# A decoder layer on one core: the opening by batch and query tile, and the output weights' scales in small pieces

**Trace summary.** One profiled execution on the slowest core, in us unless ns is written; L12 is line 12 of the kernel. 1 busy time (PEld: TensorE's weight loads), 2 busy tenths in 40 slices (PEclk: granted clock), 3 DMA queues, 4 the chain that ended last, 5 costly groups with the idle time before them and its releaser, 6 DMA issues.

```text
span 310.9 us, 6246 instructions
## 1 busy us (share of the span) xinstructions
PE 276.9 (89%) x2176; PEld 175.6 (56%) x2176; DVE 233.6 (75%) x646; ACT 183.8 (59%) x325; POOL 178.7 (57%) x276
## 2 busy tenths in 40 slices
PE   7989879879898876699998999999999889999990
PEld 7679634433453432256555655666666666565880
DVE  2767377989757896986569977889899964773646
ACT  3236446867964689456347698777776654367010
POOL 8000077865995099886254988999998664320000
PEclk9979955997999999979999999999999999999997
DMA  7939951669930007600000019400000000010001
GB/s 235 364 108 117 130 59 39 90 90 203 125 70 2 0 12 124 71 2 1 3 0 2 0 31 132 46 1 2 3 0 2 1 2 0 8 38 26 0 1 67
DMA packets 15457, 17.16 MB, mean 55 GB/s; under 512 B 2112, under 2 KB 11456, under 8 KB 15424
## 3 DMA queue, kind: packets, MB, share of 16 engines
q1 hardware_dynamic: 14464, 16.29, 29.3%
q10 hardware_dynamic: 960, 0.46, 0.5%
HBM read 7.05 MB, written 1.05 MB: 26 GB/s over the span
## 4 chain that ended last, share of the span: by engine, by line
PE 67%; DVE 16%; ACT 9%; DMA 3%; issue 3%; SPq 0%; POOL 0%; DVEq 0%; ACTq 0%
PE PT L1183 18%; PE PO L1199 14%; PE PA L1138 8%; DMA SM<-in_wq_T 3%; PE PT L1097 3%; DVE mx L915 3%; PE PA L1141 3%; PE PT L1171 3%; ACT PTs L656 3%; PE PS L1237 3%; DVE SM L911 2%; PE PS L1241 2%; PE PS L1269 2%; ACT QA L668 2%; PE PT L1207 2%
## 5 line engine op out<-in xcount | busy, mean ns | idle before, releaser
L656 ACT ACTIVATE PTs<-PT 128x512 f32<-128x512 f32 x192 | 110.6, 597 | 47.1 <-PE PT L1183 34.3
L596 POOL TENSOR_SCALAR SM<-SM,mx 128x512 f32<-128x512 f32 x128 | 97.0, 769 | 40.3 <-DVE mx L911 39.3
L911 DVE CUSTOM_DVE_ANT_0 SM<-PA,maskq 128x512 f32<-128x512 f32 x128 | 84.8, 685 | 19.3 <-PE PA L1138 19.1
L1183 PE MATMUL PT<-ident,SM 128*128 128x128 f32 x512 | 78.4, 278 | 2.1 <-ACT PTs L656 1.7
L1183 PEld LDWEIGHTS PT<-ident,SM 128*128 128x128 f32 x512 | 59.5, 141 | 26.2 <-issue 10.6
L1199 PE MATMUL PO<-PTs,V 128*32 128x256 f32 x768 | 53.5, 396 | 3.6 <-ACT QA L668 3.3
L1138 PE MATMUL PA<-KA,QA 96*128 96x512 bf16 x128 | 49.2, 390 | 5.6 <-DVE mx L911 5.3
L915 DVE TENSOR_REDUCE mx<-PA 128x2 f32<-128x512 f32 x64 | 41.1, 682 | 15.4 <-PE PA L1141 14.7
L1199 PEld LDWEIGHTS PO<-PTs,V 128*32 128x32 f32 x768 | 20.9, 111 | 25.4 <-issue 10.3
L532 POOL CAST SM<-mx 128x8 bf16<-128x8 f32 x16 | 5.3, 332 | 49.0 <-DVE mx L915 49.0
L1141 PE MATMUL PA<-KA,QA 96*128 96x256 bf16 x128 | 26.8, 304 | 3.7 <-DVE mx L915 3.5
(11 more groups left out here) (173 smaller groups left out, 381.2 us busy)
## 6 DMA issues: line engine op xcount, KB each, us to landing
QA<-parts SPq DMA_DIRECT2D x12, 192.0 KB, 6.4
QA<-x SPq DMA_DIRECT2D x12, 128.0 KB, 4.6
KA<-SM SPq DMA_DIRECT2D x6, 256.0 KB, 12.3
xT<-in_x_T SPq DMA_DIRECT2D x1, 1024.0 KB, 7.3
SM<-in_wq_T SPq DMA_DIRECT2D x1, 1024.0 KB, 10.6
SM<-in_wo_T SPq DMA_DIRECT2D x1, 1024.0 KB, 14.5
x<-in_x_tok SPq DMA_DIRECT2D x1, 1024.0 KB, 7.0
out<-O SPq DMA_DIRECT2D x4, 256.0 KB, 2.0
```

What stands on the lines that cost most here:

```text
L596: nc.gpsimd.tensor_scalar(row, row, -1.0, mx[:, u % MX_RING, n:n + 1], ALU.mult, ALU.add).then_inc(sub_done, 1)
L656: nc.scalar.activation(PTs[:, c % PT_RING, j * 512:(j + 1) * 512], PT[:, (2 * c + j) % T_RING, :], ACT.Exp, scale=-1.0 if layer(u) else 1. ...
L911: vec.tensor_tensor_reduce(SM[:, u % SM_RING, n, :], PA[:, f % A_RING, :], maskq[:, n % QT, :], 1.0, LOWEST, ALU.add, ALU.max, mx[:, u % M ...
L1183: last = nc.tensor.transpose(PT[:, n % T_RING, (i % 4) * P:(i % 4 + 1) * P], SM[:, u % SM_RING, i, k * P:(k + 1) * P], ident[:])
```

**Starting point.**

| what | value |
|---|---|
| median of 3 runs | 312.63 us |
| profiled execution | 312.67 us, span 310.9 us |
| mean granted TensorE clock | 0.954 |
| busy PE, DVE, ACT, POOL | 276.9, 233.6, 183.8, 178.7 us |
| ACT exponential L656, one 128x512 | 597 ns |
| ACT rows L668, one | 585 ns |
| DVE maxima L915, one 128x512 | 682 ns |
| DMA x (1024 KB), issue to landing | 7.3 us |
| DMA QA from the parts, issue to landing | 6.4 us |
| first transposed scores of unit 0 (L1171) | at 41.93 us |

**Reference program.**

```python
def bitnet_linear(x, weight, scale_param):
    s = jnp.maximum(jnp.mean(jnp.abs(weight), axis=1), 1e-08)
    y = jnp.einsum('bsi,oi->bso', x, jnp.sign(weight / s[:, None]))
    return jnp.nan_to_num(y * (s * scale_param)[None, None, :], nan=0.0, posinf=1e6, neginf=-1e6)

# x: (2, 256, 512); 32 query heads, 8 key/value heads, head size 16
x = _layernorm(x + _L0_attn_ref(x, ...))        # q, k, v, o by bitnet_linear; 256 keys
x = _layernorm(x + _L0_xattn_ref(x, ctx, ctx, 0, mask))   # 512 keys, no projections
x = _layernorm(x + _L0_ffn_ref(x, ...))         # 4-bit table weights, 512x512, and a bias
```

**Patch.** It loads x by batch and the query weights as a first tile of 128 columns and the rest; computes K of batch 0, then Q tile 0 of batch 0, then K of batch 1; gives the first K and Q their own range flag; sends the first Q tile from ScalarE's queue; puts V and half of batch 1's Q behind the first scores (V in units 0, the last two Q tiles of batch 1 in eight pieces of one product each in units 2 and 3, unloaded in unit 4). The absolute values of the output weights are taken in two halves in units 1 and 2, summed in smaller pieces on GpSimd, and the scales are computed in steps at later chunks, with a flag of their own. The steps of VectorE's side work have a new pace, the clamps of the table weights begin one unit later, and the dummy products at the start fall from 28 to 17. The core of the diff:

```diff
-Q_STEPS = 11
-FIRST_LEAF = 7
-POOL_UNITS = range(FIRST_LEAF, L1 - 2)
+EARLY_STEPS = {2: 1, 3: 2, 4: 1, 5: 2, 6: 1, 7: 2, 8: 1, 9: 1, 10: 2, 11: 1, 12: 2, 13: 2, 14: 1}
+FIRST_LEAF = 8
+POOL_UNITS = range(FIRST_LEAF, L1 - 1)
-WARM = (28, 28)
+WARM = (17, 18)
...
-            dma_tile(sp, xT[:], x_T.rearrange("(t p) n -> p t n", p=P), ld_x)
-            dma_tile(sp, wq_raw, wq_T.rearrange("(t p) n -> p t n", p=P), ld_wq)
+            dma_tile(sp, xT[:, :, 0:S], x_rows[:, :, 0:S], ld_x[0])
+            dma_tile(sp, wq_raw[:, :, 0:P], wq_rows[:, :, 0:P], ld_wq_first)
+            dma_tile(sp, xT[:, :, S:N], x_rows[:, :, S:N], ld_x[1])
+            dma_tile(sp, wq_raw[:, :, P:D], wq_rows[:, :, P:D], ld_wq_rest)
...
+            unload_k(0)
+            act.wait_ge(ld_wq_rest, 16)
+            nc.scalar.activation(wqT[:, :, P:D], wq_raw[:, :, P:D], ACT.Sign).then_inc(signs, 1)
+            unload_q(0, 0, 2)
+            unload_k(1)
+            send_q(act, 0)
+            act.wait_ge(ld_wo, 16)
+            link(nc.scalar.activation(woT[:], wo_raw, ACT.Sign))
+            unload_q(0, 1, 4)
+            unload_q(0, 2, 6)
+            unload_q(0, 3, 6)
+            unload_q(1, 0, 8)
+            unload_q(1, 1, 8)
...
+                    if u in (1, 2) and k == 0:
+                        part = wo_raw[:, (u - 1) * DT // 2:u * DT // 2]
+                        nc.scalar.activation(part, part, ACT.Abs).then_inc(signs, 1)
+                    if u == 4:
+                        unload_q(1, 2 + k, 4 + B * DT)
...
             def output_scales():
-                dve.wait_ge(sums_ready, 3)
-                link(scale(PS[:], vo_scales[:, KV:KV + D], 1.0, so))
-                link(vec.tensor_reduce(all_s, so, AX.X, ALU.add, apply_absolute_value=True))
+                dve.wait_ge(sums_ready, 4)
+                yield from step(vec.tensor_scalar(so, PS[:], 1.0 / D, 1e-8, ALU.mult, ALU.max))
+                vec.tensor_tensor(so, so, vo_scales[:, KV:KV + D], ALU.mult).then_inc(scales, 1)
+                yield
+                dve.wait_ge(scales, 4)
+                yield from step(vec.tensor_reduce(all_s, so, AX.X, ALU.add, apply_absolute_value=True))
...
+            for i in range(fills(0)):
+                maxima(0, i)
+            finish(split_q(2))
+            for i in range(fills(1)):
+                maxima(1, i)
+            values(0)
...
+            def later(c):
+                n = c - 2 * 4
+                if 0 <= n < 2 * DT:
+                    if n == 0:
+                        pe.wait_ge(v_out, NT)
+                    project_q(1, 2 + n // DT, (n % DT,))
+
             pe.wait_ge(signs, 1)
+            project_k(0)
+            sums(PM[:, DT:DT + 1], abs_kv[:, 0:KV], 1, 1)
+            sums(PM[:, P:P + KV], abs_kv[:, KV:2 * KV], KV, 1).then_inc(sums_ready, 1)
+            pe.wait_ge(scales, 1)
+            sums(PM[:, 0:1], abs_q[:, 0:P], 1, 2)
+            mm(PM[:, B_COL:B_COL + 4], ones[:], bound[:, 0:4], start=True, stop=True).then_inc(sums_ready, 1)
+            pe.wait_ge(signs, 2)
+            project_q(0, 0)
+            project_k(1)
+            pe.wait_ge(signs, 3)
+            pe.wait_ge(q_out, 2)
+            for o in range(1, DT):
+                project_q(0, o)
+            pe.wait_ge(scales, 2)
+            for o in range(1, DT):
+                sums(PM[:, o:o + 1], abs_q[:, o * P:(o + 1) * P], 1, 3)
+            mm(PM[:, B_COL + 4:B_COL + 6], ones[:], bound[:, 4:6], start=True, stop=True).then_inc(sums_ready, 1)
+            project_q(1, 0)
+            project_q(1, 1)
...
             for i in range(fills(0)):
                 scores(0, i)
-            for i in range(fills(1)):
+            for t in range(QT):
+                project_v(t)
+            for i in range(fills(1) - 1):
                 scores(1, i)
             turn_maxima(0)
+            scores(1, fills(1) - 1)
...
-                    if u == 3 and k == 0:
-                        pe.wait_ge(q_out, 1 + B * DT)
-                        pe.wait_ge(wo_sums, 1)
+                    if u == 5 and k == 0:
+                        pe.wait_ge(q_out, 2 + B * DT)
+                        pe.wait_ge(wo_sums, D // S)
                         mm(PS[:], ones[:], abs_o, start=True, stop=True).then_inc(sums_ready, 1)
```

More of the change, by code:

```diff
@@ L206, in table_pace @@
         clamp_pace[at] = clamp_pace.get(at, 0) + 1
-    pace, done, began = {}, -Q_STEPS, {}
+    pace, done, began = {}, 0, {}
     for u in range(UNITS):
@@ L212, in table_pace @@
             busy = u in (G + 1, G + 2, G + 3) and k == 0 or layer(u) and k == 3
-            pace[c] = 0
-            if busy or done == len(merges):
+            pace[c] = EARLY_STEPS.get(c, 0)
+            if busy or done == len(merges) or c <= max(EARLY_STEPS):
                 continue
[L216 to L221, removed]
+            whole = sum(step[0] == "leaf" for step in steps[:merges[done]])
+            at, half = slots[whole - 1]
+            if (u, k) < (at + 1, 0) if not half else (u, k) < (at + 1, 1):
+                continue
+            began[done + 1] = c
             pace[c] = 1
@@ L386, in kernel_body @@
         ld_planes = sem("ld_planes")
-        ld_x = sem("ld_x")
-        ld_wq = sem("ld_wq")
+        ld_x = [sem(f"ld_x{b}") for b in range(B)]
+        ld_wq_first = sem("ld_wq_first")
+        ld_wq_rest = sem("ld_wq_rest")
+        ld_scl = sem("ld_scl")
         ld_wkv = sem("ld_wkv")
@@ L421, in kernel_body @@
         qa_ready = [sem(f"qa_ready{n}") for n in range(len(Q_SENDS))]
-        ka1_ready = sem("ka1_ready")
+        ka1_ready = [sem(f"ka1_ready{b}") for b in range(B)]
         ka2_ready = sem("ka2_ready")
@@ L447, in dma_tile, with send_q @@
             eng.dma_start(dst, src).then_inc(s, 16)
+        def send_q(eng, n):
+            b, o0, o1 = Q_SENDS[n]
+            eng.wait_ge(q_split, 2 + n + (n >= K_LATE))
+            for s in range(SLOTS):
+                dma_tile(eng, QA[s * HD:(s + 1) * HD, b, :, o0:o1, :], q_parts[b][:, Q_PART[s], o0:o1, :], qa_ready[n])
         @block.sync
@@ L463, in send_k @@
                 for s in range(SLOTS):
[L464 to L471, removed]
-            sp.wait_ge(q_split, 1)
-            send_k(KA1, k_parts, ka1_ready)
-            for n in range(len(Q_SENDS)):
-                send_q(n)
+                    dma_tile(sp, ka[s * HD:(s + 1) * HD], source[:, K_PART[s]], ready)
+            sp.wait_ge(q_split, 1)
+            send_k(KA1[:, :, 0:S], k_parts[:, :, 0:S], ka1_ready[0])
+            for n in range(1, len(Q_SENDS)):
+                if n == K_LATE:
+                    sp.wait_ge(q_split, 2 + K_LATE)
+                    send_k(KA1[:, :, S:N], k_parts[:, :, S:N], ka1_ready[1])
+                send_q(sp, n)
             sp.wait_ge(qa_ready[-1], 16 * SLOTS)
@@ L480, in _ @@
             send_k(KA2, c_parts, ka2_ready)
-            sp.wait_ge(scales, 4)
+            sp.wait_ge(scales, 5)
             dma_tile(sp, maskq[:], mask.rearrange("(t p) k -> p t k", p=P), ld_mask)
@@ L555, in split_context @@
                     yield
-                pool.wait_ge(ka1_ready, 16 * SLOTS)
+                pool.wait_ge(signs, 5)
+                halves = [slice(h * S, (h + 1) * S) for h in range(D // S)]
+                for i in range(DT // 2):
+                    for half in halves:
+                        ins = nc.gpsimd.tensor_tensor(wo_raw[:, i, half], wo_raw[:, i, half], wo_raw[:, DT // 2 + i, half], ALU.add)
+                    link(ins)
+                    yield
+                for h, half in enumerate(halves):
+                    nc.gpsimd.tensor_tensor(abs_o[:, h], wo_raw[:, 0, half], wo_raw[:, 1, half], ALU.add).then_inc(wo_sums, 1)
+                yield
+                for b in range(B):
+                    pool.wait_ge(ka1_ready[b], 16 * SLOTS)
                 link(nc.gpsimd.memset(V2[:], 0.0))
@@ L561, in split_context @@
                 yield
-                pool.wait_ge(signs, 3)
                 pool.wait_ge(scales, 4)
                 for i in range(DT):
-                    nc.gpsimd.tensor_tensor(woT[:, i, :], woT[:, i, :], so, ALU.mult).then_inc(wo_scaled, 1)
+                    for half in halves:
+                        nc.gpsimd.tensor_tensor(woT[:, i, half], woT[:, i, half], so[:, half], ALU.mult).then_inc(wo_scaled, 1)
                     yield
@@ L605, in _ @@
                         clamp(*next(leaves_left))
-                for _ in range(2 * (1 <= u <= 8)):
+                for _ in range(2 - (u == 7) if 1 <= u <= 9 else 0):
                     next(between, None)
@@ L630, in _ @@
             nc.scalar.activation(wkvT[:], wkv_raw, ACT.Sign).then_inc(signs, 1)
[L631 to L647, removed]
+            act.wait_ge(ld_wq_first, 16)
@@ new lines, in _, with unload_k, unload_q @@
+            nc.scalar.activation(wqT[:, :, 0:P], wq_raw[:, :, 0:P], ACT.Sign).then_inc(signs, 1)
+            def unload_k(b):
+                act.wait_ge(q_ready, 1 + 2 * b)
+                act.wait_ge(scales, 1)
```

(128 more changed lines are left out.)

98 lines of the change are left out of this document (49 added, 49 removed).

**Forecast.** TensorE's program was taken to set the pace: 9.0 + 2.0 - 2.7 - 2.7 - 1.2 - 1.0 = 3.4 us, plus about 1 us for dummy products and clock, 4.4 us, giving 308.2 us, range 303.8 to 312.2 us.

**Outcome.** New time over old: 0.9766, so faster.

The changed kernel takes 305.23 us, median of 10 runs (302.76 to 307.38), against 312.61 us for the kernel before (10 runs, 310.48 to 313.75). The ratio is 0.9766, 95% interval 0.9724 to 0.9808: 7.3 us faster, where 4.4 us were forecast. Medians are of all runs of a kernel, while ratios leave out its slow executions, so a ratio can differ a little from the quotient of two medians.

A forecast was written before the change was run, and what follows sets the result against it.

The forecast's parts named there:

- The opening: Before unit 0: V and two Q tiles leave the chain, first transposed scores 9 us earlier, near 33 us.
- The smaller waits for loads: Ahead of the first scores: about 2 us less waiting for full loads and reductions, counted within the 9 us.
- The price of what is moved: Units 0 to 4: V costs 2.7 us, late Q pieces 2.7 us, ScalarE's unloads 1.2 us, VectorE's added work 1.0 us.
- TensorE's moved products: V in unit 0 and eight Q pieces in units 2 and 3 cost TensorE 2.7 us each.
- ScalarE's unloads: In unit 4, four copies of the late Q pieces cost about 1.2 us beyond ScalarE's slack.
- VectorE's share: Split of batch 1's K and half of V's scaling fall to a nearly full VectorE, costing 1 us.
- The scales in steps: At 66 to 70 us: output scales computed in steps and later, not in one go, win about 2 us.
- Clock and dummy products: Fewer dummy products and a shorter stretch at half clock win about 1 us together.
- The way to the other side: Opening: six ScalarE sends delay Q, TensorE idles, half clock lengthens, moved work doubles; 314.5 us; slower by over 0.5%: 0.08.

**Why the prediction held its range and missed its sum.**

The main cause of the measured 7.3 us is the order of TensorE's work in the opening. V and two of batch 1's Q tiles no longer stand ahead of the first scores: with just that order put back the kernel took 312.69 us in a session where the kernel before took 315.0 us, ratio 0.9949 against 0.9766, so 5.7 us of the gain hang on it (by the two intervals give or take 2 us). The forecast of 4.4 us had the direction and this cause right. What it had wrong is the price of the work that was moved, and that is told below.

**The opening.** Forecast: first transposed scores 9 us earlier, near 33 us. Measured: 34.43 us, 7.5 us earlier. The first scores start 8.2 us earlier (27.75 us, was 35.97). From there to the first transposed scores the changed kernel needs 0.7 us more: GpSimd splits unit 0's maxima in 2.0 us (from 30.56 us), was 1.1 us, while VectorE splits a part of Q beside it. The smaller waits for loads were right in kind: with x and the query weights each loaded in one transfer again, unit 0 started 3.8 us later and the span was 2.5 us longer in the trace; the timed runs (ratio 0.9807, interval 0.9702 to 0.9912, against 0.9766) don't prove it by themselves.

**The price of what is moved.** This step failed. The prediction charged TensorE's moved products with 5.4 us, ScalarE's unloads with 1.2 us and VectorE with 1.0 us. With twelve of the sixteen late products left out, units 0 to 8 took 43.55 us against 44.24, so these products cost 0.7 us net, where three quarters of the 5.4 us would be 4.1 us (granted clock 0.88 without them, 0.96 with them). VectorE's share was the dear one. Windows from unit 0 to unit 8 (columns: stretch, length, then busy PE, PEld, DVE, ACT, POOL, clock, DMA share, GB/s), first of the kernel before with the scales in steps (the same units without the moved work):

```profile
41.60:79.80 38.20, 35.56 (x309) 17.71 (x307) 34.71 (x76) 30.80 (x57) 27.79 (x57) 0.86 0.61 100
```

and of the changed kernel:

```profile
34.84:79.08 44.24, 38.72 (x341) 21.78 (x339) 40.23 (x89) 33.68 (x64) 30.75 (x69) 0.96 0.45 64
```

VectorE is busy 34.71 us of 38.20 and 40.23 us of 44.24, 91% in both: 5.5 us more work in 6.0 us more time. That share is an average of two stages. From unit 0 to 2, the same two kernels:

```profile
41.60:54.42 12.82, 12.53 (x79) 5.91 (x77) 10.43 (x20) 8.55 (x15) 10.53 (x22) 0.59 0.23 39
```

```profile
34.84:48.16 13.32, 11.99 (x97) 7.71 (x95) 10.55 (x26) 9.19 (x17) 10.10 (x29) 0.87 0.39 45
```

Here VectorE is busy only 79% in the changed kernel and TensorE 90%. The stage grew by 0.5 us although the clock was better, which suggests that the better clock paid for part of V there. From unit 2 to 8, in this order: the kernel before with the scales in steps, the changed kernel, the changed kernel with twelve late products left out, and the changed kernel with the old order put back:

```profile
54.42:79.80 25.38, 23.03 (x230) 11.80 (x230) 24.29 (x57) 22.25 (x42) 17.26 (x36) 1.00 0.80 130
```

```profile
48.16:79.08 30.92, 26.73 (x245) 14.07 (x244) 29.67 (x64) 24.49 (x48) 20.65 (x40) 1.00 0.48 72
```

```profile
48.99:79.49 30.50, 25.34 (x233) 12.35 (x232) 29.55 (x63) 24.55 (x47) 20.65 (x40) 0.94 0.49 74
```

```profile
54.38:85.13 30.75, 24.81 (x230) 11.95 (x230) 29.77 (x65) 23.19 (x43) 20.84 (x41) 0.94 0.47 73
```

The last three have VectorE work of 29.6 to 29.8 us and take 30.5 to 30.9 us, though TensorE's work differs by 1.9 us and ScalarE's by 1.4 us (the last two at a clock of 0.94). The first has 5.4 us less VectorE work and takes 5.5 us less. So in this stage the length follows VectorE, which is busy 96 to 97% of it. With the late Q products and ScalarE's late unloads, charged with 1.2 us, both back in the opening, it is only 0.2 us shorter. What grew is seen in its groups in the changed kernel over that stretch (columns end with busy time and mean ns of one, then idle time):

```profile
L925 DVE TENSOR_SCALAR masks<-planes 128x256 int32<-128x256 int32 x8 | 5.2, 756 | 0.0
...
L899 DVE TENSOR_TENSOR V<-PS,SM 128x128 f32<-128x128 f32 x4 | 1.0, 283 | 0.0
...
L802 DVE TENSOR_TENSOR V<-SM,V 128x256 bf16<-128x256 f32 x1 | 0.9, 854 | 0.0
...
L831 DVE COPY guard_tmp<-ident 1x1 f32<-1x1 f32 x5 | 0.7, 138 | 0.8 <-DVE V L899 0.7
```

The split of batch 1's K, V's scaling and the range guards came over from the opening, and the masks take 5.2 us, 4.2 us in the other kernel and 3.2 us before. No run took VectorE's part away alone, and each window is one execution, so this is read from the windows and not shown by a run of its own. The total of 6.0 us is near the 7.6 us charged, but by luck, since most of it was charged to the wrong engine. It is also a net figure: the clock was 0.50 only from 36 to 39 us, where the kernel before had it from 41 to 53 us, and how much of the moved work that paid for is not separated.

**The scales in steps.** Forecast 2 us; right in mechanism, mis-sized. In one go again, ahead of unit 6, they cost 3.4 us of the time (ratio 0.9876, interval 0.9773 to 0.9979, against 0.9766, interval 0.9724 to 0.9808; not clear of noise by itself) and 3.6 us between units 4 and 8 of the trace. In the kernel before, the same steps shorten units 4 to 8 by 3.2 us. The prediction read the loss from one stretch of 4 us, TensorE's 1.90 us of idle time at 66 to 70 us; the fall of the clock right behind it (0.61 over 70 to 74 us) belonged to the same event. Nor does VectorE wait for the scales in that stretch, as the prediction has it: it computes them in one block from 64.55 to 67.31 us, and what waits is TensorE, for the maxima.

**Clock and dummy products.** Forecast 1 us for both. The tail is 1.3 us shorter in every kernel with ten dummy products fewer ahead of the last tiles; no run changed that alone. What the shorter half clock gives stays open. With 21 dummy products that kept the kernel before at full clock through its first units, it took 313.57 us, ratio 1.0018 with an interval from 0.9955 to 1.008: units 0 to 2 got 3.0 us shorter, but the dummy products delayed unit 0 by 1.9 us, and 2.2 us were lost between units 8 and 10.

**The sum from the traces.** Opening 7.7, units 0 to 8 of the kernel before against the same with steps 41.80 - 38.20 = 3.6, moved work 44.24 - 38.20 = 6.0 paid, units 13 to 16 0.7 won, tail 1.3: 7.7 + 3.6 - 6.0 + 0.7 + 1.3 = 7.3 us, the difference of the two spans. It closes by construction, as its terms are stretches of the same two traces; only the split into 3.6 won and 6.0 paid comes from a third one. Beside the forecast, the opening gave 1.3 us less, the scales 1.6 us more, the moved work cost 1.6 us less, and the tail with units 13 to 16 gave 1.0 us more than the 1 us set for clock and dummy products: 2.9 us in all, the distance from 4.4 to 7.3 us. The parts undone alone make more than the whole (5.7, 3.4 and, by the trace, 2.5 us make 11.6). That would fit parts which pay only together, but the first two are uncertain by 2 and 3.5 us. Every kernel built on the changed one is faster between units 13 and 16 than the kernel before, by 0.4 to 1.2 us; whether the later clamps make that was not tried.

**The way to the other side**, a late Q part that starves TensorE and a longer half clock, did not occur. The first scores of unit 0 started right behind the last product ahead of them, at 27.75 us, none of TensorE's waits between 26 and 80 us ended with a transfer, and the clock was 0.50 for 3 us instead of 12.

**What to carry to other kernels.**

Ask which engine is full where work is moved to, and price each engine's share there: twelve products put behind the first scores cost 0.7 us net here, while VectorE, busy 96% from unit 2 to 8, got 5.4 us more work and the stage took 5.5 us longer. Look at stages one by one, as the engine that is full can differ between them. A block of dependent instructions on the engine that feeds the pipeline costs its length and more (3.2 us without maxima, 3.6 us of time here), and cutting it into steps can pay; but move what waits for its result at the same time, or the wait comes back on another engine, as GpSimd's 5.5 us showed. Dummy products are to be counted out where they stand on the chain: ten fewer went with 1.3 us less in the tail here, and nine that stood ahead of unit 0 delayed it by 1.9 us.

**What the runs showed of the hardware.**

VectorE's small instructions can be slow beside GpSimd. The kernel before, its timeline at 72 to 75 us:

```profile
72.27 2.49 POOL L565 TENSOR_TENSOR woT<-woT,tmp 128x512 f32<-128x512 f32 x2
...
72.71 0.87 DVE L874 TENSOR_TENSOR clamp_high<-lut 128x32 f32<-128x32 f32 x1
...
73.50 1.30 DVE L875 TENSOR_TENSOR clamp_low<-lut 128x32 f32<-128x32 f32 x1
```

The changed kernel, where GpSimd does nothing wide at that time:

```profile
69.44 0.19 DVE L936 TENSOR_TENSOR clamp_high<-lut 128x32 f32<-128x32 f32 x1
...
69.54 0.21 DVE L937 TENSOR_TENSOR clamp_low<-lut 128x32 f32<-128x32 f32 x1
```

The same two instructions take 2.17 us beside GpSimd's products and 0.40 us without them. The Trainium skill, page "SBUF — State Buffer", section "Who interferes with whom", has a VectorE instruction with two SBUF inputs contend with a GpSimd instruction that reads SBUF, the loser being blocked for a whole instruction; with GpSimd's products at about 1.25 us each, the trace agrees: the second VectorE instruction ends at 74.80 us, the second product at 74.76 us.

The masks, which have one SBUF input, are slow beside GpSimd as well. The changed kernel, VectorE and GpSimd:

```profile
60.02 3.02 DVE L925 TENSOR_SCALAR masks<-planes 128x256 int32<-128x256 int32 x2
...
59.57 1.47 POOL L569 TENSOR_TENSOR SM<-SM 128x256 f32<-128x256 f32 x2
60.98 1.80 POOL L573 MEMSET V<- 128x2048 f32 x1
```

The kernel before, where GpSimd does nothing wide at that time:

```profile
64.09 0.62 DVE L864 TENSOR_SCALAR masks<-planes 128x256 int32<-128x256 int32 x2
```

Two masks take 3.02 us beside two sums and a memset, and 0.62 us without them. The eight masks are the same work in both kernels and take 5.2 us in one and 3.2 us in the other, so a part of the price paid from unit 0 to 8 is where VectorE met GpSimd, not added work.
